# Unused TensorE products in six slots of the last batch and ahead of the first FFN pass

## What was changed

Where a slot of the last batch has no main use, six products of 512 columns are issued between turn_probs and values. They read Wo's first two slices and write the bank that the next real use will overwrite, after a wait that this bank has been emptied. After each of the first three w2 transposes four such products are issued, and after the fourth fourteen, into bank 0. Nothing reads their results.

```diff
+            def idle_products(n, bank):
+                for _ in range(n):
+                    pe.matmul(bank, W["o"][0][:, 0, 0:P], W["o"][0][:, 1, :], start=True, stop=True)
...
                     turn_probs(b, u)
+                    if last and not main_uses(b, u):
+                        n = min(ring_number[b, use] for v in range(u, UN) for use in main_uses(b, v))
+                        emptied(n - RING)
+                        idle_products(6, work_bank[(n - len(before_loop)) % RING])
                     for use in small_uses(b, u) + main_uses(b, u):
                         fill_work(u, use)
                     values(b, u, parity)
...
             for n in range(W2_AHEAD):
                 turn_w2(n)
+                idle_products(4 if n < W2_AHEAD - 1 else 14, banks[:, 0, :])
             pe.wait_ge(work_done, ALL_OTHERS)
             pe.wait_ge(w2_placed, W2_AHEAD)
             for t in range(TT):
                 turn_x(t)
```

## The computation

```python
x = x + attention(layernorm(x), ctx, ctx)        # 16 heads of 32, band of 128 around the diagonal
# attention: q,k,v = projections; softmax(where(band, q k^T * scale, -1e9)) v, then Wo
y = layernorm(x)
s = max(y) / 255;    yq = clip(round(y / s), 0, 255) * s      # one scale for the whole tensor
wq = per-row int8 rounding of w1, w2
h = relu(yq @ w1q.T + b1q)
s = max(h) / 255;    hq = clip(round(h / s), 0, 255) * s
x = x + hq @ w2q.T + b2q
```

## Where the time went without the edit

| what | us |
|---|---|
| median of the runs | 943.74 |
| the profiled execution's own time | 942.28 |
| its span | 940.6 |
| TensorE busy | 865.1 (92%) |
| VectorE busy | 736.6 (78%) |
| ScalarE busy | 556.5 (59%) |
| GpSimd busy | 423.7 (45%) |

### Profiler output for the unedited kernel

One profiled execution on the slowest core, in us unless ns is written; L12 is line 12 of the kernel. 1 busy time (PEld: TensorE's weight loads), 2 busy tenths in 40 slices (PEclk: granted clock), 3 DMA queues, 4 the chain that ended last, 5 costly groups with the idle time before them and its releaser, 6 DMA issues.

```text
span 940.6 us, 19306 instructions
## 1 busy us (share of the span) xinstructions
PE 865.1 (92%) x6700; PEld 583.1 (62%) x6724; DVE 736.6 (78%) x2245; ACT 556.5 (59%) x1695; POOL 423.7 (45%) x491
## 2 busy tenths in 40 slices
PE   3798999999999999999999999977789999889996
PEld 2576777777777777777777777745545444334442
DVE  3557787878778888887878888875668888799997
ACT  2346565665665656756666666655567433379983
POOL 1125865865875677577586577654400000000000
PEclk9899999999999999999999999987879999999998
DMA  9500030130221221022032030025256765759972
GB/s 295 174 1 2 1 139 32 57 136 24 69 91 69 68 81 67 34 92 91 24 113 91 24 113 2 12 82 222 57 168 235 243 229 207 268 174 356 365 255 97
DMA packets 49040, 114.24 MB, mean 121 GB/s; under 512 B 7600, under 2 KB 7600, under 8 KB 47920
## 3 DMA queue, kind: packets, MB, share of 16 engines
q1 hardware_dynamic: 48944, 113.01, 34.9%
HBM read 77.87 MB, written 35.13 MB: 120 GB/s over the span
## 4 chain that ended last, share of the span: by engine, by line
PE 46%; issue 25%; DVE 22%; ACT 6%; POOL 1%; POOLq 0%; DVEq 0%; ACTq 0%
PE banks L677 20%; PE banks L905 10%; PE banks L776 4%; PE banks L765 4%; PE banks L795 4%; ACT probs L948 4%; DVE neg_max L1206 3%; DVE banks L1193 3%; DVE pT L1215 3%; PE banks L717 2%; DVE banks L1201 2%; DVE res_stats L1180 1%; DVE stats L1135 1%; DVE w L1247 1%; DVE am L1240 1%
## 5 line engine op out<-in xcount | busy, mean ns | idle before, releaser
L621 POOL TENSOR_TENSOR pT<-pT,sides_T 128x512 f32<-128x512 f32 x128 | 165.7, 1294 | 133.8 <-ACT pT L958 132.5
L948 ACT ACTIVATE probs<-banks,neg_max 128x128 f32<-128x128 f32 x512 | 181.7, 372 | 36.6 <-DVE neg_max L1206 34.0
L630 POOL TENSOR_TENSOR probs<-probs,recip 128x512 f32<-128x512 f32 x128 | 134.4, 1060 | 83.6 <-DVE recip L1211 83.0
L1193 DVE COPY_PREDICATED banks<-below,banks 128x256 f32<-128x256 int32 x256 | 96.5, 423 | 76.0 <-issue 75.6
L958 ACT COPY pT<-banks 128x512 f32<-128x512 f32 x128 | 75.2, 588 | 115.5 <-PE banks L776 115.5
L905 PE MATMUL banks<-w2T,hq 128*128 128x512 bf16 x502 | 112.4, 383 | 8.4 <-DVE hq L1442 7.9
L878 PE MATMUL banks<-xqT,w1T 128*128 128x512 bf16 x498 | 118.0, 385 | 1.7 <-DVE xqT L1360 1.0
L948 ACT ACTIVATION_READ_ACCUMULATOR probs<-banks,neg_max 128x1 f32 x512 | 107.5, 210 | 0.0
L795 PE MATMUL banks<-pT,v 128*32 128x128 f32 x2048 | 85.7, 285 | 22.9 <-DVE pT L1215 22.8
L1206 DVE TENSOR_REDUCE neg_max<-banks 128x2 f32<-128x256 f32 x256 | 95.8, 417 | 0.0
L905 PEld LDWEIGHTS banks<-w2T,hq 128*128 128x128 bf16 x512 | 50.0, 98 | 70.5 <-issue 6.3
(11 more groups left out here) (162 smaller groups left out, 1895.4 us busy)
## 6 DMA issues: line engine op xcount, KB each, us to landing
h_groups<-ring SPq DMA_DIRECT2D x14, 768.0 KB, 3.8
c_nat<-in_ctx SPq DMA_DIRECT2D x8, 1024.0 KB, 7.6
x_rows<-res SPq DMA_DIRECT2D x32, 256.0 KB, 2.0
x_in<-x_rows SPq DMA_DIRECT2D x32, 256.0 KB, 4.0
x_res<-x_rows SPq DMA_DIRECT2D x32, 256.0 KB, 4.7
h_groups<-ring SPq DMA_DIRECT2D x14, 512.0 KB, 2.9
x_nat<-in_x SPq DMA_DIRECT2D x8, 768.0 KB, 5.5
res<-in_x SPq DMA_DIRECT2D x24, 256.0 KB, 3.4
```

Source lines behind the costliest of these rows:

```text
L621: pool.tensor_tensor(pT[:, 2, :].rearrange("p (h q) -> p h q", h=HG), pT[:, 0, :].rearrange("p (h q) -> p h q", h=HG), sides_T[:, 1, :].un ...
L630: pool.tensor_tensor(probs[:, r, :, :], probs[:, r, :, :], recip[:, r, :].unsqueeze(2).to_broadcast([P, HG, P]), ALU.mult).then_inc(probs_ ...
L948: last = act.activation(probs[:, r, h, :], score_bank[h][:, n * 2 * P:n * 2 * P + P], ACT.Exp, scale=-1.0, bias=neg_max[:, r, h:h + 1], ac ...
L1193: last = dve.copy_predicated(four[:, :, 0, :], below[:, :].bitcast(I32).unsqueeze(1).to_broadcast([P, 2, P]), four[:, :, 1, :])
```

## A guess before measuring

The prediction took TensorE, slowed to clock 0.50 after idling, to be on the chain in the last batch's slots and passage. 3.0 + 4.8 + 1.6 - 1.2 = 8.2 us less gave 935.6 us, 8 times in 10 between 931.5 and 941.0.

## Measured

Run time went down by 0.74%.

The changed kernel took 934.90 us, the median of 20 runs; the kernel before, run beside it, took 942.12 us. The ratio is 0.9926, with a 95% interval of 0.9916 to 0.9936: 7.0 us less (0.0074 x 942.12). One of the 20 runs, 947.77 us at a mean granted clock of 0.939, is a slow run and is not in the ratio. In the other 19 the mean clock goes from 0.982 (938.40 and 937.03 us) to 0.989 (932.62 and 932.25 us), so one kernel's own executions differ by up to 6 us, and with the clock. A mean over the whole run doesn't say in which part of it they differ. The profiled execution took 934.21 us and has a span of 932.5 us, and its mean granted clock is 0.986, where it was 0.97.

A forecast was written before the change was run, and what follows sets the result against it.

The forecast's parts named there:

- TensorE is slow on the path because its clock fell when it had idled: Last batch's attention slots, about 616 to 662 us: granted clock falls after idling, stays 0.50; full clock would halve times.
- The six added products fit in a slot's wait: Between a slot's transposes and value products: six cost 1.4 us, inside the 1.55 us TensorE waits for VectorE's mask product.
- First slow stretch: Last batch, 628 to 638 us: values 0.6, scores 1.0, transposes 0.5, projection products 0.9, together 3.0 us less.
- Second slow stretch: Last batch, 649 to 662 us: three value groups and four sets of transposes or scores, about 4.8 us less.
- 1.2 us given back to GpSimd's mask product: In the last batch's slots, GpSimd's second mask product ends later than the first values and takes back about 1.2 us.
- The passage: Before the first FFN pass: eleven products in 4.90 us would take 2.5; of 2.4 us, two thirds counted, 1.6 us.
- The other side: In slots and passage: clock not held, six fillers cost 2.6 us, x transposes 2 us later; about 948 us; slower 0.04.

## Looking back

### Why the prediction was right, and where it missed

The forecast was 935.6 us, 8.2 us less than 943.74; measured were 934.90 us, 7.2 us less than the 942.12 us of the kernel before beside it (7.0 us by the ratio). That the time came within 0.7 us is in part luck: the gain was put about 1.2 us too high, but it was taken off a median of three runs, 943.74 us, that is 1.6 us above the median of twenty. The main cause of the gain is that TensorE no longer runs at half clock in the last batch's slots: in the profiled execution the time at 0.50 there fell from 23.9 us to 0, and with it 6.65 of the 68.74 us between slot 3's value products and the x transposes. That it is the slots was shown by doing one part alone: products in the slots only gave 935.39 us, products at the passage only 941.52 us. That it is mostly TensorE's work, and not the extra wait or the order of issue, was shown by shrinking the products to 64 columns with all waits kept: 941.05 us (ratio 0.9988, 0.9972 to 1.0005). In the profiled execution of that kernel 2.62 of the 6.65 us came back, with 17.1 us at half clock.

**TensorE is slow on the path because its clock fell when it had idled.** Right, in two stretches of the last batch. Before, the clock was 0.50 at 652 to 654 us, scores of a pair of slots took 2.02 us of the chain and four transposes 1.06 us. After, the clock was 1.00 there, and they took 1.07 and 0.62 us. The Trainium skill, "TensorE: Matmul & The Clock Gate", section "What's actually happening", says that the throttled state is the default and activity releases it; by that rule idle waits cost the clock and work in them keeps it, and the traces here agree, with 0 us at 0.50 in the slots where all six waits were filled.

**The six added products fit in a slot's wait.** Right. They took 1.63 us by the timeline (1.4 was forecast, from 0.23 us each; the timeline counts to the end of the last one, which lasts longer than the 0.23 us from one to the next), and TensorE still waited 0.16 to 1.09 us for VectorE behind them.

**First slow stretch (628 to 638 us before), 3.0 us.** Right: from slot 7's value products to slot 8's the kernel before took 7.89 us (631.88 to 639.77) and the changed one 5.02 (630.52 to 635.54), 2.87 less. From slot 3's to slot 7's value products only 0.10 us came back, although TensorE was slow in a part of it: VectorE was the last to be waited for there.

**Second slow stretch (649 to 662 us before), 4.8 us, and 1.2 us given back to GpSimd's mask product.** The sum of 3.6 us held, its make-up only in part. From slot 10's value products to slot 13's it was 15.10 us (648.77 to 663.87) and is 11.20 (644.51 to 655.71), so 3.90 came back; from there to the x transposes 0.25 us was lost again (19.88 and 20.13 us). GpSimd took less than the 1.2 us: slot 11's value products took 0.97 us where others took 0.65, so 0.32 us, with a weight load that waited 0.39 us for the mask product, and one group of transposes waited 0.18 us for GpSimd's normalised weights. VectorE has another part that was not foreseen: in slot 12 the chain runs through VectorE's masking of the scores, its maxima (0.66 us) and its mask product (0.61 us), and TensorE waits 0.46 us behind the six added products.

**The passage, 1.6 us.** This is the step that missed. The passage is the way from the last slots to the first FFN pass; the products added there, the last fourteen above all, were to hold the clock into the first eleven FFN products, so that these took 2.5 us in place of 4.90, and two thirds of the 2.4 us were counted. In the changed kernel's trace they took 4.90 us again, and the part from the x transposes to the end fell by 0.2 us. The clock stayed at 1.00 through the fourteen products and was lost at about 678 us, while TensorE worked only now and then: two groups of transposes of 0.83 and 1.13 us between the last added product at 675.1 and the first FFN product at 679.5. The size of what was to be had was right: with products between the transposes of x as well, twelve FFN products took 2.75 us and the part behind was 2.6 us shorter. What was wrong was to weigh it at two thirds. With the very same instructions at the passage, the first eleven FFN products took 4.90 us in the changed kernel, 4.04 with slots 6 and 10 filled and 2.53 with slots 4, 7, 11 and 12 filled. So it is had in some executions and not in others; how often within one kernel isn't shown, as one execution of each was profiled. The medians show nothing of it: with the passage products alone the ratio was 0.9996 (0.9981 to 1.0012), and without them, the slots filled, the time was 935.39 us against 934.90. The same page of the Trainium skill, "TensorE: Matmul & The Clock Gate", section "What's actually happening", says that the hardware's look at activity runs freely and doesn't start with the kernel, so that the switch varies from run to run; by that rule one pattern of work gives several outcomes. The three figures above, from three kernels, fit that, and so does the changed kernel's mean clock, which went from 0.982 to 0.989 among 19 runs.

**The other side, about 948 us with the clock not held.** It wasn't met: with all six slots filled the clock held. What it would have cost is shown where the clock did fall, with slots 4, 7, 11 and 12 alone filled, and it is less than was feared. There six products took 2.83 us in slot 7 and 2.44 us in slot 11 instead of 1.63. They ran where TensorE would have waited for VectorE: from slot 6's value products to slot 7's it took 3.74 us, where it was 3.68 before the change, and from slot 10's to slot 11's 4.12 us, where it was 3.67. The clock was back by the next scores, and the slots took 63.59 us in all, still 5.15 us less than before.

**What stays open.** Which waits lose the clock. It isn't the single longest: with only slots 6 and 10 filled, a wait of 1.84 us in slot 4 left the clock at 1.00 and one of 1.54 us in slot 11, behind another of 1.09 us, lost it, and that kernel took 939.85 us. Nor does low time translate into a fixed loss: there it fell from 23.9 to 13.6 us and the slots became only 1.04 us shorter, while with 6.8 us of it they were 5.15 us shorter. Whether a given slot loses it may differ from one execution to the next; only one execution of each kernel was profiled.

### What to carry to other kernels

Look at the granted clock beside the chain: where TensorE is on the path at 0.50 and waits for other engines in between, unused products in those waits (fillers) can pay for themselves, here 7 us of 942. Fill the waits with no more than the wait is long, and try which of them are needed, as their length doesn't tell: the two longest of six alone gave about a third of the gain (939.85 us), and the other four alone gave 933.27 us, not to be told from all six. A block of products that ends 4.4 us ahead of the dense work gave nothing that the median shows. Judge it by the median of many runs, and in a trace by the duration of the work behind the fillers, between two points of the trace that both kernels have, since the part ahead of them varied by 2.2 us here.

### What the runs showed of the hardware

- The clock was lost while TensorE waited no longer than 2.5 us at a time, and work stood between the waits: in the kernel before in waits of 2.49 and 2.48 us, with slots 6 and 10 filled once behind one of 1.54 us, after the clock had held through one of 1.84 us.
- Where products ran at half clock inside a wait, the clock was back for the work behind them. With slots 4, 7, 11 and 12 filled the time at half clock in the slots was 6.8 us, where it had been 23.9 us, although the clock fell in both places. With slot 7 left open and slots 6 and 10 filled, it fell in slot 7 too and the scores behind took 2.09 us; with slot 7 filled they took 1.15 us.
- In one execution of each kernel, six products of 64 columns per slot occupied TensorE for 0.83 us by the timeline at full clock, but the clock was at 0.50 for 17.1 us in the slots; six of 512 columns, 1.63 us, left none.
